# 16 bit decoding, a later second stack, six late exponential places and per-head GpSimd additions

### What is the reference?

```python
x = x + 0.5 * ffn(layernorm(x), packed, scales)
x = x + attention(layernorm(x), Wq, bq, Wk, bk, Wv, bv, Wo, bo)
x = x + 0.5 * ffn(layernorm(x), packed, scales)

# ffn: each int32 word holds eight 4 bit values: sign and one of 0 .5 1 1.5 2 3 4 6
w = LUT[(word >> (4 * k)) & 15] * scale[group of 128 inputs]   # [2816, 512] and [512, 1408]
gate, up = split(x @ w_gu.T)
y = (silu(gate) * up) @ w_down.T
return y / sqrt(mean(y * y) + 1e-6)

# attention, per head
A = softmax(where(causal, Q @ K.T / sqrt(32), -inf))
return (A @ V) @ Wo + bo
```

### What was edited?

The decoding shifts become `tensor_scalar` on 16 bit words, with the masks as immediates, and the join becomes a `tensor_tensor`; the two mask tiles and their memsets go. The copies of the second head group's stack are issued after the row copies of query tile 1 and not after those of tile 0. From step 120 of 160 the exponentials rotate over six places, the two new ones in the memory of the stacked Q of even head groups. GpSimd adds two steps in four operations of one head (512 columns) and not in two of two heads. For batch 0 the split of the value weights stands ahead of all projections, and not between them. The last tile of the first FFN adds its residual in one VectorE operation and not in a ScalarE scaling and a GpSimd addition. ScalarE's copy of weighed values waits only for its own head group's stack.

```diff
@@ decode_dve
-    u = p.pk[:, :, :].rearrange("p a b -> p (a b)").bitcast(U32)[:, 192 * i:192 * i + 192]
-    sign, size = (p.masks[:, 2 * j:2 * j + 2].bitcast(U32).broadcast_to([128, 192]) for j in range(2))
+    u = p.pk[:, :, :].rearrange("p a b -> p (a b)").bitcast(U16)[:, 384 * i:384 * i + 384]
...
-            e.scalar_tensor_tensor(p.t1[m % 2][:, :].bitcast(U32), u, 12 - 4 * m, sign, ALU.logical_shift_left,
-                                   ALU.bitwise_and).then_inc(*p.V.up())
+            e.tensor_scalar(p.t1[m % 2][:, :], u, 12 - 4 * m, 0x8000, ALU.logical_shift_left,
+                            ALU.bitwise_and).then_inc(*p.V.up())
...
-            e.scalar_tensor_tensor(p.vv[:, m, half].bitcast(U32), u, abs(sh), size,
-                                   ALU.logical_shift_left if sh >= 0 else ALU.logical_shift_right,
-                                   ALU.bitwise_and).then_inc(*p.V.up(("bits", i, m)))
+            e.tensor_scalar(p.vv[:, m, half], u, abs(sh), 0x0E00,
+                            ALU.logical_shift_left if sh >= 0 else ALU.logical_shift_right,
+                            ALU.bitwise_and).then_inc(*p.V.up(("bits", i, m)))
...
-            e.scalar_tensor_tensor(v, v, 0, p.t1[(m - 1) % 2][:, :].bitcast(U32), ALU.logical_shift_left,
-                                   ALU.bitwise_or).then_inc(*p.V.up())
+            e.tensor_tensor(v, v, p.t1[(m - 1) % 2][:, :], ALU.bitwise_or).then_inc(*p.V.up())
@@ ffn_act, ffn_pool, ffn_dve, ffn_sp: the last tile's "last"
-        elif what == "last" and not f.final(at[0]):
+        elif what == "last" and at[0] < NT - 1:
...
-            e.scalar_tensor_tensor(x, f.Y[tb], p.r4[:, tb:tb + 1], x, ALU.mult, ALU.add).then_inc(
+            e.scalar_tensor_tensor(x, f.Y[tb] if f.ph else p.ysb[tb][:, :], p.r4[:, tb:tb + 1], x, ALU.mult, ALU.add).then_inc(
@@ Qkv.order
+        if b == 0:
+            yield from (("split", 2, c) for c in range(KC))
         yield from (("tail", x) for x in tail[0])
-        beside = {1: [("tail", x) for x in tail[1] + tail[2]] + [("norm", 1)] * 8,
-                  4: [("split", 2, 0), ("split", 2, 1)], 5: [("split", 2, 2)], 6: [("split", 2, 3)]}
+        beside = {1: [("tail", x) for x in tail[1] + tail[2]] + [("norm", 1)] * 8}
+        if b:
+            beside.update({4: [("split", 2, 0), ("split", 2, 1)], 5: [("split", 2, 2)], 6: [("split", 2, 3)]})
@@ Att
-        self.E = [p.at([128, 4, 512], F32, o + 8192 * i) for i in range(NE)]
+        self.E = [p.at([128, 4, 512], F32, x) for x in [o + 8192 * i for i in range(NE)] + [QS0 + 98304, QS0 + 106496]]
+    def place(self, n):
+
+        g = 3 * len(self.steps) // 4
+        if n < g:
+            return n % NE, n - NE
+        i = (n - g) % (NE + 2)
+        return i, n - NE - 2 if n >= g + NE + 2 else g - NE + i if i < NE else None
@@ Att.order
-                if ev == ("rows", 0, 0):
+                if ev == ("rows", 0, 1):
                     out.append(("stack", 1))
@@ att_act
-            if n >= NE:
-                m = n - NE + 1 if n % 2 == 0 else n - NE
-                e.wait_ge(*t.sum_done.at((b, m)))
+            place, m = t.place(n)
+            if m is None:
+                e.wait_ge(*t.exp_done.at((b, t.last_step(2), 3)))
+            elif m >= 0:
+                e.wait_ge(*t.sum_done.at((b, m + 1 - m % 2)))
...
-                for i in range(2):
-                    for j in range(4):
-                        e.wait_ge(*t.stacked[i][j].at((b, hg if hg % 2 == i else max(hg - 1, i))))
+                for j in range(4):
+                    e.wait_ge(*t.stacked[hg % 2][j].at((b, hg)))
@@ add_steps, called with many=1 by att_pool, and with 2 by att_dve in the late steps
-    for h in range(2):
-        c = slice(2 * h, 2 * h + 2)
+    for h in range(4 // many):
+        c = slice(many * h, many * h + many)
         e.wait_ge(*t.av_done.at((b, n - 1)))
-        e.wait_ge(*t.exp_done.at((b, n, 2 * h + 1)))
-        x = t.E[(n - 1) % NE][:, c, off:512]
-        e.tensor_tensor(x, x, t.E[n % NE][:, c, off:512], ALU.add).then_inc(*made.up((b, n, h)))
+        e.wait_ge(*t.exp_done.at((b, n, many * h + many - 1)))
+        x = t.E[t.place(n - 1)[0]][:, c, off:512]
+        e.tensor_tensor(x, x, t.E[t.place(n)[0]][:, c, off:512], ALU.add).then_inc(*made.up((b, n, h)))
```

More of the change, by code:

```diff
@@ L9 @@
 U16 = mybir.dt.uint16
-U32 = mybir.dt.uint32
 ALU = mybir.AluOpType
@@ L187, in constants @@
         self.two14 = take([128, 4], F32, 16)
-        self.masks = take([128, 4], U16, 16)
         self.st = take([128, 4, 6], F32, 96)
@@ L301, in __init__ @@
         self.isd_made, self.rms_made, self.y_scaled = (p.sign(n + x) for x in ("isd_made", "rms_made", "y_scaled"))
-        self.final_out = p.sign(n + "final_out") if ph else None
+        self.final_out = p.sign(n + "final_out")
         self.ring, self.Y = Ring(p.b[0:4]), p.b[4:8]
@@ L627, in decode_dve @@
     half = slice(384 * (i % 2), 384 * (i % 2) + 384)
-    u = p.pk[:, :, :].rearrange("p a b -> p (a b)").bitcast(U32)[:, 192 * i:192 * i + 192]
-    sign, size = (p.masks[:, 2 * j:2 * j + 2].bitcast(U32).broadcast_to([128, 192]) for j in range(2))
-    if i == 0:
-        e.wait_ge(*p.set_signals.at("masks"))
+    u = p.pk[:, :, :].rearrange("p a b -> p (a b)").bitcast(U16)[:, 384 * i:384 * i + 384]
     e.wait_ge(*f.pk_in.at("all"))
@@ L637, in decode_dve @@
             e.wait_ge(*p.V.now())
-            e.scalar_tensor_tensor(p.t1[m % 2][:, :].bitcast(U32), u, 12 - 4 * m, sign, ALU.logical_shift_left,
-                                   ALU.bitwise_and).then_inc(*p.V.up())
+            e.tensor_scalar(p.t1[m % 2][:, :], u, 12 - 4 * m, 0x8000, ALU.logical_shift_left,
+                            ALU.bitwise_and).then_inc(*p.V.up())
             yield
             sh = 9 - 4 * m
-            e.scalar_tensor_tensor(p.vv[:, m, half].bitcast(U32), u, abs(sh), size,
-                                   ALU.logical_shift_left if sh >= 0 else ALU.logical_shift_right,
-                                   ALU.bitwise_and).then_inc(*p.V.up(("bits", i, m)))
+            e.tensor_scalar(p.vv[:, m, half], u, abs(sh), 0x0E00,
+                            ALU.logical_shift_left if sh >= 0 else ALU.logical_shift_right,
+                            ALU.bitwise_and).then_inc(*p.V.up(("bits", i, m)))
             yield
         if m >= 1:
-            v = p.vv[:, m - 1, half].bitcast(U32)
+            v = p.vv[:, m - 1, half]
             e.wait_ge(*p.V.at(("bits", i, m - 1)))
-            e.scalar_tensor_tensor(v, v, 0, p.t1[(m - 1) % 2][:, :].bitcast(U32), ALU.logical_shift_left,
-                                   ALU.bitwise_or).then_inc(*p.V.up())
+            e.tensor_tensor(v, v, p.t1[(m - 1) % 2][:, :], ALU.bitwise_or).then_inc(*p.V.up())
             if m == 4:
@@ L713, in ffn_dve @@
                 gate_dve(e, p, f, n)
-        elif what == "last" and f.final(at[0]):
+        elif what == "last" and at[0] == NT - 1:
             tt, tb = at
@@ L751, in constants_pool @@
     c = p.set_signals
-    e.memset(p.masks[:, 0:2], 0x8000).then_inc(*c.up())
-    e.memset(p.masks[:, 2:4], 0x0E00).then_inc(*c.up("masks"))
     e.memset(p.idf[:, :], 0.0).then_inc(*c.up("i0"))
@@ L886, in ffn_sp @@
             tt, tb = at
-            e.wait_ge(*(f.final_out if f.final(tt) else f.x_out).at((tt, tb)))
+            e.wait_ge(*(f.final_out if tt == NT - 1 else f.x_out).at((tt, tb)))
             e.dma_start(f.dst[tt, tb], p.xr[tb][:, :]).then_inc(*f.stored.up(tt))
@@ L1131, in features_dve @@
     if b == 0 and f == 2:
-        e.wait_ge(*p.f[0].x_out.at((NT - 1, 0)))
+        e.wait_ge(*p.f[0].final_out.at((NT - 1, 0)))
     e.tensor_copy((p.qs, p.ks)[n][:, f, 0, 512 * tt:512 * tt + 512], q.q32[s][:, :]).then_inc(
@@ L1460, in att_pe @@
                 k = e.matmul(AV[32 * j:32 * j + 32, off:512], p.v[:, kt, 32 * h:32 * h + 32],
-                             t.E[n % NE][:, j, off:512], start=kt == 0, stop=kt == 4 * qt + 3)
+                             t.E[t.place(n)[0]][:, j, off:512], start=kt == 0, stop=kt == 4 * qt + 3)
             k.then_inc(*t.av_done.up((b, n)))
@@ L1468, in att_pe @@
                 e.wait_ge(*t.inverted.at((b, *t.steps[n - 2][0:2], 0)))
-            e.wait_ge(*(t.late_added if n >= t.late[b] else t.e_added).at((b, n, 1)))
+            e.wait_ge(*(t.late_added.at((b, n, 1)) if n >= t.late[b] else t.e_added.at((b, n, 3))))
             for j in range(4):
-                k = e.matmul(RS[32 * j:32 * j + 32, off:512], p.ones[:, :], t.E[(n - 1) % NE][:, j, off:512],
+                k = e.matmul(RS[32 * j:32 * j + 32, off:512], p.ones[:, :], t.E[t.place(n - 1)[0]][:, j, off:512],
                              start=kt == 1, stop=last)
@@ L1511, in att_act @@
             e.wait_ge(*t.sc_done.at((b, n, j)))
-            if n >= NE:
-                m = n - NE + 1 if n % 2 == 0 else n - NE
-                e.wait_ge(*t.sum_done.at((b, m)))
+            place, m = t.place(n)
[3 more added lines that the diff above has]
```

(17 more changed lines are left out.)

### What did one profiled run look like?

The page is one execution under the profiler, slowest core; times in us unless marked ns, Lnnn a source line. Parts: engine busy times, 40 slices in busy tenths (PEclk is TensorE's granted clock), DMA queues, the critical chain, the costliest instruction groups (busy, mean ns, idle before and its releaser), DMA issues.

```text
span 2744.0 us, 39443 instructions
## 1 busy us (share of the span) xinstructions
PE 2589.1 (94%) x14559; PEld 1361.4 (50%) x14559; DVE 1935.7 (71%) x3379; ACT 1475.2 (54%) x2834; POOL 1510.9 (55%) x1061
## 2 busy tenths in 40 slices
PE   5799999999898999999999989999999999999998
PEld 3455555555673333333278723333334555555554
DVE  7987777767647877777475577777764877777765
ACT  3366666665323566666622246656665466666664
POOL 4556666665322566666342236666662556666665
PEclk8999999999999999999999999999999999999999
DMA  2002311121023020200050210202002501111101
GB/s 63 1 31 93 127 47 47 47 93 47 31 57 70 6 50 4 65 5 3 3 199 31 71 42 6 48 6 64 6 3 102 196 16 47 47 47 47 47 31 47
DMA packets 78016, 136.34 MB, mean 50 GB/s; under 512 B 19551, under 2 KB 24698, under 8 KB 77694
## 3 DMA queue, kind: packets, MB, share of 16 engines
q1 hardware_dynamic: 77822, 133.81, 15.7%
HBM read 71.12 MB, written 34.34 MB: 38 GB/s over the span
## 4 chain that ended last, share of the span: by engine, by line
PE 70%; DVE 11%; POOL 5%; ACT 5%; issue 4%; SPq 2%; DMA 1%; POOLq 0%; DVEq 0%; ACTq 0%
PE pp L96 55%; PE ps L96 14%; DVE sb L117 5%; POOL sb L105 5%; ACT sb L102 5%; DVE sb L111 4%; SPq L138 2%; PE ps L99 1%; DVE sb L105 1%; DVE sb L108 0%; DMA sb<-sb 0%; DMA sb<-xc 0%; PE pp L99 0%; DVE sb L123 0%; DVE sb L114 0%
## 5 line engine op out<-in xcount | busy, mean ns | idle before, releaser
L96 PE MATMUL pp<-sb,sb 128*128 128x512 f32 (+10 forms) x11128 | 2199.9, 439 | 64.3 <-DVE sb L105 15.1
L105 POOL TENSOR_TENSOR sb<-sb,sb 128x512 f32<-128x512 f32 (+6 forms) x1042 | 1503.2, 1464 | 1220.4 <-ACT sb L102 422.2
L96 PEld LDWEIGHTS pp<-sb,sb 128*32 128x32 f32 (+4 forms) x11128 | 1076.0, 131 | 930.5 <-issue 369.6
L102 ACT ACTIVATE sb<-pp 128x512 f32<-128x512 f32 (+5 forms) x1394 | 667.1, 550 | 457.9 <-PE pp L96 427.7
L96 PE MATMUL ps<-sb,sb 128*128 128x512 f16 (+7 forms) x2888 | 758.8, 350 | 59.0 <-DVE sb L111 22.3
L117 DVE TENSOR_REDUCE sb<-ps 128x1 f32<-128x512 f32 (+3 forms) x772 | 492.5, 668 | 151.2 <-PE ps L96 148.6
L102 ACT ACTIVATE sb<-sb 128x512 fp32r<-128x512 f32 (+4 forms) x515 | 308.5, 605 | 516.5 <-DVE sb L111 368.0
L96 PEld LDWEIGHTS ps<-sb,sb 128*128 128x128 f16 (+4 forms) x2888 | 241.0, 101 | 397.7 <-DVE sb L117 104.8
L111 DVE SCALAR_TENSOR_TENSOR sb<-ps,sb,sb 128x512 f32<-128x512 f32 x437 | 320.5, 748 | 132.1 <-PE ps L96 100.9
L111 DVE SCALAR_TENSOR_TENSOR sb<-pp,sb,sb 128x512 f32<-128x512 f32 x447 | 324.3, 746 | 109.2 <-PE pp L96 106.5
L117 DVE TENSOR_REDUCE sb<-pp 128x1 f32<-128x512 f32 (+3 forms) x348 | 232.6, 668 | 88.4 <-PE pp L96 87.9
(11 more groups left out here) (26 smaller groups left out, 398.0 us busy)
## 6 DMA issues: line engine op xcount, KB each, us to landing
sb<-sb SPq DMA_DIRECT2D x144, 128.0 KB, 2.4
sb<-L_attn_X SPq DMA_DIRECT2D x64, 256.0 KB, 3.4
sb<-xa SPq DMA_DIRECT2D x64, 256.0 KB, 4.6
sb<-xc SPq DMA_DIRECT2D x64, 256.0 KB, 3.5
xa<-sb SPq DMA_DIRECT2D x32, 256.0 KB, 2.0
xc<-sb SPq DMA_DIRECT2D x32, 256.0 KB, 5.1
out<-sb SPq DMA_DIRECT2D x32, 256.0 KB, 2.0
dd<-sb SPq DMA_DIRECT2D x11, 512.0 KB, 5.7
```

The source lines that it names most:

```text
L96: return self.e.matmul(*a, **k) if self.e else self
L102: return self.e.activation(*a, **k) if self.e else self
L105: return self.e.tensor_tensor(*a, **k) if self.e else self
```

### How long did it take before?

| | before |
|---|---|
| median of 3 runs | 2748.12 us |
| the profiled execution | 2745.77 us, span 2744.0 us |
| TensorE (PE) busy | 2589.1 us, 94% |
| VectorE (DVE) busy | 1935.7 us, 71% |
| ScalarE (ACT) busy | 1475.2 us, 54% |
| GpSimd (POOL) busy | 1510.9 us, 55% |
| 50 to 100 us: PE, DVE, POOL busy, granted clock | 35.70, 45.58, 27.70 us, 0.86 |
| 850 to 900 us: the same | 40.69, 37.09, 18.62 us, 0.93 |
| 1300 to 1350 us: the same, ACT | 45.39, 24.79, 29.73 us, 1.00, ACT 34.08 |
| 2050 to 2100 us: the same, ACT | 45.92, 19.56, 11.65 us, 1.00, ACT 34.96 |

### What was predicted before the run?

TensorE was taken as the bound. Decoding minus 9, second stack minus 11, late exponentials about minus 5, additions by head 0 to minus 2 and about 1 us lost were summed to minus 24 us, 2724 us; range 2705 to 2743 us.

### What happened to the run time?

Faster: a run takes 1.6% less time than it did.

The changed kernel took 2705.34 us, the median of 4 runs (2702.5 to 2706.69), against 2748.82 us for the kernel before beside it (2747.58 to 2750.58). The ratio is 0.984, 95% interval 0.9823 to 0.9857. The profiled execution took 2706.69 us, of which the span is 2704.9 us.

What follows compares the result with a forecast made beforehand.

Steps and rivals of the forecast that it cites:

- early value weight split and fused residual: Batch 0's value weights and last tile of the first FFN: moves work TensorE hardly waits for, about 1 us lost.
- late exponentials: Last attention steps of each batch: six places return about 5 us of TensorE's 22.1 us of waits for ScalarE.
- additions by head: GpSimd's additions in attention: start earlier, cost a little more time on an engine with room, 0 to minus 2 us.
- decoding: First token tile: shorter shifts let the third start before GpSimd's first addition, saving about 1.3 us in some 8 chunks; minus 9 us.
- second stack: First scores of query tile 2: nearly all of 11.0 us DMA waits returns, some 2 us from clock; minus 11 us.
- What bounds the kernel: Whole kernel: TensorE, busy 94% of the span; only about 155 us idle, plus lower clock after idling, can be won.
- The way to slower: First-tile decoding: 16 bit operations run one element per cycle, 0.2 us more for each of 132; adds 26 us, 2750 us.

### Why was the prediction right in direction and short by half?

The forecast was 24 us less, 2724 us, with a range of 2705 to 2743 us; the median fell by 43.5 us to 2705.34 us, the lowest edge of the range. The missing 19.5 us lie mainly in three terms: the early value weight split and fused residual (forecast 1 us lost, 8.8 us gained), the late exponentials (5 and 12.6 us), and the additions by head, which the sum counts at nothing (3.3 us). The decoding gave some 2 us less than forecast.

The main cause of the 43.5 us is that three hold-ups of TensorE in attention went, 32.0 us together. Six places for the late exponentials gave 12.6 us: with four places put back alone, the late steps took 5.5 and 7.1 us more. The second stack behind the row copies gave 10.6 us: put back alone, attention took 5.3 us more in each batch. The start of attention of batch 0, with the early value weight split and the fused residual, took 8.8 us less between the two traces; 6.2 us of it were lost when the split alone was undone and 0.4 us when the residual alone was, and for the remaining 2.2 us no run stands. The rest is the 16 bit decoding (6.7 us between the medians: with 32 bit decoding put back alone the kernel took 2712.06 us) and GpSimd's additions by head (3.3 us in the attention stretches: with additions of two heads put back alone they were that much longer, though that kernel as a whole took 2698.03 us, as its profiled execution had the shorter course of decoding described below). These parts add up to 42.0 us.

- **What bounds the kernel.** Forecast: TensorE, with about 155 us of idle time as all that can be won. TensorE's busy time fell by 12.7 us and its idle time by 26.4 us. TensorE as the bound held, but idle time and clock were not all that could be won: in the late steps of the two batches the busy time of the same matmuls fell by 3.0 and 4.6 us, though the granted clock was already 1.00 there before. Matmuls that were held up stood as busy.
- **Decoding.** Forecast: 9 us less, since a slightly shorter shift lets a third one start ahead of GpSimd's additions. That happens in one of two rhythms into which the chunks of the first tile fall: four shifts take 1.98 us beside four GpSimd additions, and TensorE waits 1.94 us where it waited 3.41 us before. What failed is that this would be so in every execution and in some 8 chunks: it was in four of six traces, and there in four chunks in a row. In the other rhythm the shifts start amid five GpSimd instructions without a gap, four take 5.04 us and TensorE waits 3.82 us. The first FFN was 657.7 us with this long rhythm (the changed kernel's trace) and 647.3 us with the short one, 661.0 us before and 663.1 us with 32 bit decoding put back. The working doesn't give the forecast either: 1.3 us in each of 8 chunks is 10.4 us, before anything from the clock.
- **Second stack.** Forecast: 11 us less. Measured 10.6 us, of which 9.8 us are waits of TensorE for DMAs, so the clock gave less than the 2 us forecast. Cause and size held.
- **Late exponentials.** Forecast: 5 us, read from TensorE's 22.1 us of waits for ScalarE. This step mis-sized its term: it measured 12.6 us. The waits stayed at 20.5 us, because they were no measure of it: in the late steps before, TensorE stood idle for 3.5 us of 49.5 us in each batch. What should have been read is the time of a pair of steps (two steps of 128 keys), with ScalarE's wait for a free place in it; it went from 5.47 to 4.60 us.
- **Additions by head.** Forecast: 0 to 2 us less, from earlier starts. Measured 3.3 us, by another mechanism: a small VectorE subtraction on the way to the scores ended with the GpSimd addition beside it, and took 0.37 us beside additions of 1.27 us and 1.31 us beside those of 2.34 us. TensorE's waits for it in batch 0 were 0.9 us and 3.4 us in all.
- **Early value split and fused residual.** Forecast: about 1 us lost, since they "move work that TensorE hardly waits for". This step failed outright. The longest wait of the whole kernel, 10.86 us at 700 to 711 us in the trace before, was for just this work: the value projections of the first tile need the last split of the value weights, which stood on VectorE behind the tail of the first FFN and the normalization. After the change the waits there were 1.90 and 0.90 us. With the split alone undone a wait of 10.39 us was back and the stretch 6.2 us longer; with the fused residual alone undone it was 0.4 us longer.
- **The way to slower.** One element per cycle in the 16 bit operations didn't come about. Undisturbed, a shift of 384 elements begins 0.17 us after the one before, and a join 0.27 us, the same as an operation on 192 elements of 32 bits; the records themselves are 0.25, 0.35 and 0.35 us long. So the shifts became shorter and the joins did not. The Trainium skill, "VectorE: DVE Perf Modes", section "The perf-mode tier table", has `tensor_scalar` on bf16 data in SBUF at up to four elements per cycle and `tensor_tensor` at two. At the page's 0.96 GHz one element per cycle would be 0.40 us for 384 elements and two would be 0.20 us, estimates from the page; the trace, on 16 bit integers, lies below the first for both and below the second for the shifts, and so agrees.

The wait of VectorE for GpSimd was put in the prediction as a look of things, and the runs bear it out: four shifts, which alone start 0.17 us apart, took 5.04 us beside GpSimd, the small subtraction above became longer with GpSimd's additions alone, and operations with one operand in PSUM took 0.74 to 0.75 us beside GpSimd and apart from it. The Trainium skill, "SBUF — State Buffer", section "Who interferes with whom", says that a VectorE instruction with two SBUF inputs or in a two-port mode contends with GpSimd for a shared port pair, and, for the two-port modes, that who issues first blocks the other for a whole instruction. The traces agree, with both kinds of instruction waiting on VectorE's side, and show waits on GpSimd's side too; they also show that VectorE can lose many turns in a row (below).

### What carries over to other kernels?

Read the period of a loop that is closed by buffers, not the wait that the busiest engine shows in it; and before calling moved work harmless, look up which instruction released the longest single wait. Busy time of the engine that bounds the kernel can hold waits as well, as it did in the late steps. Where VectorE and GpSimd both read SBUF, the length of GpSimd's instructions and the start of one engine's work against the other's decide what VectorE's take: 1.98 or 5.04 us for the same four shifts here. A part whose gain hangs on such a start is judged by several executions and by its own stretch of the trace.

### What did the runs show of the hardware?

- Two rhythms of one and the same code: in four of the six traces with 16 bit decoding, TensorE's waits for VectorE in the middle of the first tile came every 10.5 us and lasted 1.92 to 1.97 us; in the other two they came every 13.1 to 14.4 us and lasted 3.8 us, in the changed kernel's trace for two chunks. With 16 bit decoding the executions of one kernel spread over 4.2 us (the changed kernel) to 22.9 us (2700.42 to 2723.32, with the value weight split put back), with 32 bit decoding over 3.6 us in four executions. The rhythms explain 10 us of such a spread.
- A VectorE operation can be held for far more than one GpSimd instruction: in the output projection of the run with the second stack put back, one subtraction stood with 13.92 us, while ten further GpSimd additions of some 1.3 us began and ended. The three behind it took 0.68 us each.
- GpSimd's instructions can be held too: in the changed kernel the same four subtractions took turns with GpSimd's additions, 6.64 us in all, and those additions took 1.75 us each. A GpSimd operation that takes 1.16 us with no VectorE operation beside it (128x512, f32 to f16) took 3.09 us at 1417.67 us of that trace, beside four VectorE operations.
